# Recurrent layers and attention as two chains per slot, in separate banks and buffers, slots half a round apart

**Trace summary.** How to read it: one execution, slowest core, us unless ns; L and a number is a source line. 1 busy time by engine, 2 the same in 40 slices (tenths; PEclk the granted TensorE clock), 3 DMA queues, 4 the chain that set the end, 5 groups by cost and what they waited for, 6 DMA issues and landing times. The chain is left out here.

```text
span 1800.2 us, 31454 instructions
## 1 busy us (share of the span) xinstructions
PE 1633.8 (91%) x10634; PEld 1223.1 (68%) x10634; DVE 1448.3 (80%) x3408; ACT 1222.9 (68%) x2368; POOL 689.2 (38%) x873
## 2 busy tenths in 40 slices
PE   4898998989989898998989989899998989989896
PEld 2576776857667586776867768576675867768575
DVE  3698787887878888787887878878787887878875
ACT  2758667586776767668676675867768686675853
POOL 1243442425434243342524424253343534425243
PEclk8999999999999999999999999999999999999998
DMA  2001000010100101000010100101001010000000
GB/s 83 19 1 42 7 30 19 1 41 6 36 10 6 35 6 41 6 17 29 0 41 6 31 16 0 41 6 41 6 11 30 6 41 6 23 24 1 13 1 12
DMA packets 57646, 35.54 MB, mean 20 GB/s; under 512 B 2944, under 2 KB 53376, under 8 KB 57600
## 3 DMA queue, kind: packets, MB, share of 16 engines
q1 hardware_dynamic: 55728, 33.76, 6.3%
q10 hardware_dynamic: 1872, 1.19, 0.2%
HBM read 26.48 MB, written 8.45 MB: 19 GB/s over the span
## 5 line engine op out<-in xcount | busy, mean ns | idle before, releaser
L917 POOL TENSOR_TENSOR HTL<-HT,HTH 128x512 fp32r<-128x512 f32 x160 | 206.2, 1289 | 394.2 <-DVE HTH L1135 306.0
L923 POOL TENSOR_TENSOR XN<-XT,HT 128x512 f32<-128x512 f32 x160 | 222.3, 1389 | 120.8 <-ACT XT L766 120.8
L902 POOL TENSOR_TENSOR VE<-MV,EPSILON 128x4 f32<-128x4 f32 x128 | 35.0, 273 | 566.3 <-DVE MV L1012 566.3
L763 ACT ACTIVATE XT<-P,BRZ 128x512 f32<-128x512 f32 x160 | 110.4, 690 | 171.6 <-PE P L543 171.4
L503 PE MATMUL P<-HTH,WHHH 128*128 128x512 f32 x480 | 215.1, 448 | 0.0
L504 PE MATMUL P<-HTH,WHHL 128*128 128x512 f32 x480 | 189.3, 394 | 0.0
L1108 DVE SCALAR_TENSOR_TENSOR T<-P,BHH,XT 128x512 f32<-128x512 f32 x160 | 119.0, 744 | 79.1 <-ACT XT L763 79.1
L748 ACT ACTIVATE SC<-SC 128x512 f32<-128x512 f32 x256 | 146.7, 632 | 48.8 <-DVE SC L1062 48.1
L522 PEld LDWEIGHTS P<-A,H 128*128 128x128 f32 x1280 | 164.2, 191 | 15.4 <-ACT H L776 3.5
L1062 DVE TENSOR_TENSOR SC<-P,ADJT 128x512 f32<-128x512 f32 x256 | 162.8, 684 | 11.9 <-PE P L465 11.9
L522 PE MATMUL P<-A,H 128*128 128x128 f32 x1280 | 168.9, 275 | 0.0
(11 more groups left out here) (117 smaller groups left out, 4205.4 us busy)
## 6 DMA issues: line engine op xcount, KB each, us to landing
XIN<-in_x SPq DMA_DIRECT2D x32, 256.0 KB, 2.8
ADJ<-in_adj SPq DMA_DIRECT2D x32, 256.0 KB, 2.8
CAP<-cap_dram SPq DMA_DIRECT2D x32, 256.0 KB, 3.2
out<-OUT SPq DMA_DIRECT2D x32, 256.0 KB, 2.3
SC<-in_w2t ACTq DMA_DIRECT2D x1, 320.0 KB, 3.5
SC<-in_wiht ACTq DMA_DIRECT2D x1, 192.0 KB, 3.8
SC<-in_whht ACTq DMA_DIRECT2D x1, 192.0 KB, 4.9
W<-in_w ACTq DMA_DIRECT2D x2, 64.0 KB, 4.8
```

The lines of the kernel that those rows point to most:

```text
L917: pool.tensor_tensor(S.HTL[:, :, :], S.HT[:, :, :], S.HTH[:, :, :].bitcast(F32), ALU.subtract).then_inc(S.s_htl, 1)
L923: pool.tensor_tensor(S.ZH[:, :, :], S.ZG[:, :, :], S.HT[:, :, :], ALU.mult)\
```

**Timings so far.**

| | before |
|---|---|
| time, median of 3 (lowest to highest) | 1793.5 us (1792.66 to 1796.12) |
| span of the profiled execution | 1800.2 us |
| PE (TensorE matmul) busy | 1633.8 us, 91%, 10634 instructions |
| PEld (weight loads) busy | 1223.1 us, 68% |
| DVE (VectorE) busy | 1448.3 us, 80%, 3408 instructions |
| ACT (ScalarE) busy | 1222.9 us, 68%, 2368 instructions |
| POOL (GpSimd) busy | 689.2 us, 38%, 873 instructions |

**Task.**

```python
h = relu(layernorm(x));  x = x + L0(h)   # softmax((h W) h^T * adj, masked keys) h
h = relu(layernorm(x));  x = x + L1(h)   # 8 heads of 16: xt = h W + b; tanh((xt C) xt^T * adj) xt
h = relu(layernorm(x));  x = x + L2(h) * mask
h = relu(layernorm(x));  x = x + adj @ (h W3) + bias

def L2(h):                               # A = (adj != 0)
    for l in range(5):
        agg = A^T @ (h @ weight[l])
        gi = agg @ w_ih.T + b_ih;  gh = h @ w_hh.T + b_hh
        r = sigmoid(i_r + h_r);  z = sigmoid(i_z + h_z)
        n = tanh(i_n + r * h_n)
        h = (1 - z) * n + z * h
    return h
```

**Change tried.** Each slot's four banks are divided: G0 and G1 belong to the recurrent layers, C and D to attention, heads and convolution. Gates, candidates, residual rows and the adjacency get buffers of their own (`R`, `ZG`, `ZH`, `H3`, `XB`, `ADJC`), so a slot's recurrent layers run beside attention and heads of its next group, and three copies are added or moved (`keep_rows`, `keep_adj`, `features_natural` on DVE). Gate r and gate z take turns in G1, r first; the candidate is built in G0: hidden part, `reset` in place, then the input part accumulates on top, which drops `n_input`. `n_share` computes (z-1)*n in one operation, which drops `one_minus_z`. Both warm-up stages are dropped, transposes of the head features become four matmuls with `W1R`, the heads' scores are weighed for one graph over two banks at once (128x1024), and the small `COUNT` copy is dropped. All engines get new orders; in PE's the second slot stands about half a round behind the first, and the pipeline has six rounds unrolled ahead of its loop instead of three.

```diff
-LAG = 2
+LAG = 5
-        self.P = [psum(f"P{n}_{b}", [128, GROUP, 128], F32) for b in range(4)]
+        self.PP = psum(f"P{n}", [128, 4, GROUP, 128], F32)
+        self.P = [self.PP[:, b] for b in range(4)]
+        self.G0, self.G1, self.C, self.D = self.P
...
-            def keep_warm(S, i):
-                pe.matmul(S.P[0][:, :, :], W0[:, :], S.HAT[:, :, :], start=True, stop=True)
-            def keep_warm_late(S, i):
-                pe.matmul(S.P[3][:, :, :], W0[:, :], S.HAT[:, :, :], start=True, stop=True)
...
-            def turn_head_features(S, i):
-                for t, bank in ((0, S.P[0]), (1, S.P[3])):
-                    for b in range(GROUP):
-                        last = pe.transpose(bank[:, b, :], S.XT[:, t, b, :], IDENT[:, :])
+            def head_features_natural(S, i):
+                pe.wait_ge(S.s_yl, TILES * PAIR * i + PAIR)
+                for b in range(GROUP):
+                    last = pe.matmul(S.D[:, b, :], S.HAT[:, b, :], W1R[:, :], start=True, stop=True)
...
+            def reset_high(S, i, l):
+                pe.wait_ge(S.s_hth, LAYERS * i + l + 1)
+                after(pe, S.s_zg, LAYERS * i + l)
+                hidden_high(S.G1, 0, S)
+            def reset_low(S, i, l):
+                pe.wait_ge(S.s_htl, LAYERS * i + l + 1)
+                pe.matmul(S.G1[:, :, :], WHHH[:, 0, :], S.HTL[:, :, :], start=False, stop=False)
+            def reset_input(S, i, l):
+                pe.wait_ge(S.s_agh, LAYERS * i + l + 1)
+                ... two matmuls into G1 (VH, VL with AGH)
+            def reset_input_low(S, i, l):
+                pe.wait_ge(S.s_agl, LAYERS * i + l + 1)
+                ... one matmul into G1 (VH with AGL), s_r_ps
+            def candidate_hidden(S, i, l):
+                pe.wait_ge(S.s_agl, LAYERS * i + l + 1)
+                pe.wait_ge(S.s_htl, LAYERS * i + l + 1)
+                ... three matmuls into G0, s_n_ps
+            def update(S, i, l):
+                pe.wait_ge(S.s_r, LAYERS * i + l + 1)
+                ... six matmuls into G1, s_z_ps
+            def candidate_input(S, i, l):
+                pe.wait_ge(S.s_t, LAYERS * i + l + 1)
+                ... three matmuls onto G0 (start=False), s_in_ps
...
             def reset(S, i, l):
-                dve.scalar_tensor_tensor(out=S.T[:, :, :], in0=S.P[1][:, :, :],
+                dve.scalar_tensor_tensor(out=S.G0[:, :, :], in0=S.G0[:, :, :],
                                          scalar=BHH[:, 2:3], in1=S.R[:, :, :], ...)
-            def one_minus_z(S, i, l): ...
-            def n_input(S, i, l): ...
             def n_share(S, i, l):
-                dve.tensor_tensor(S.Q[:, :, :], S.NG[:, :, :], S.OMZ[:, :, :], ALU.mult)
+                dve.scalar_tensor_tensor(out=S.Q[:, :, :], in0=S.ZG[:, :, :], scalar=1.0,
+                                         in1=S.NG[:, :, :], op0=ALU.subtract, op1=ALU.mult)
+            def keep_adj(S, i): ... dve.tensor_copy(S.ADJC[:, :, :], S.ADJT[:, :, :])
+            def keep_rows(S, i): ... dve.tensor_copy(S.XB[:, :, :], S.XA[:, :, :])
+            def features_natural(S, i): ... dve.tensor_tensor(S.XN[...], S.D[:, :, :], B1R[...], ALU.add)
...
             def one_round(n):      # PE, part of the new order
+                at(aggregate, first, n - 4, 4)
+                at(attend, second, n - 3)
+                at(reset_low, first, n - 4, 4)
+                at(scores, first, n - 3, 3)
+                at(turn_new, second, n - 4, 1)
+                at(reset_input, first, n - 4, 4)
+                at(candidate_hidden, first, n - 4, 4)
+                at(reset_input_low, first, n - 4, 4)
+                at(turn_heads, first, n - 3, 0)
+                at(aggregate, second, n - 4, 2)
...
```

More of the change, by code:

```diff
@@ L341, in one_round @@
             def one_round(n):
[L343 to L350, removed]
+                at(next_cap, first, n - 1)
+                at(next_cap, second, n - 2)
+                at(store, second, n - 4)
+                at(next_adj, second, n - 2)
+                at(next_x, first, n - 1)
+                at(next_adj, first, n - 1)
+                at(store, first, n - 3)
+                at(next_x, second, n - 1)
             pipeline(sp, one_round)
@@ new lines, in one_round @@
+                at(reset_high, second, n - 4, 1)
+                at(similarities, second, n - 3)
+                at(reset_input, first, n - 4, 3)
+                at(head_features_natural, first, n - 3)
+                at(aggregate, second, n - 4, 1)
+                at(reset_low, second, n - 4, 1)
+                at(reset_input_low, first, n - 4, 3)
+                at(scores, first, n - 3, 0)
+                at(candidate_hidden, first, n - 4, 3)
+                at(reset_input, second, n - 4, 1)
@@ new lines, in one_round @@
+                at(reset_input_low, second, n - 4, 1)
+                at(update, first, n - 4, 3)
+                at(scores, first, n - 3, 1)
+                at(candidate_input, first, n - 4, 3)
+                at(candidate_hidden, second, n - 4, 1)
+                at(update, second, n - 4, 1)
+                at(candidate_input, second, n - 4, 1)
+                at(heads, first, n - 3, 0)
+                at(turn_new, first, n - 4, 3)
+                at(reset_high, first, n - 4, 4)
+                at(turn_e, second, n - 3)
@@ new lines, in one_round @@
+                at(reset_high, second, n - 4, 2)
+                at(turn_adj, second, n - 3)
+                at(heads, first, n - 3, 1)
+                at(update, first, n - 4, 4)
+                at(turn_heads, first, n - 3, 1)
+                at(reset_low, second, n - 4, 2)
+                at(candidate_input, first, n - 4, 4)
+                at(reset_input, second, n - 4, 2)
+                at(reset_input_low, second, n - 4, 2)
+                at(candidate_hidden, second, n - 4, 2)
+                at(turn_ha, second, n - 3, 1)
@@ new lines, in one_round @@
+                at(update, second, n - 4, 2)
+                at(turn_new, first, n - 4, 4)
+                at(head_features, second, n - 3, 0)
+                at(candidate_input, second, n - 4, 2)
+                at(head_features, second, n - 3, 1)
+                at(turn_h2, first, n - 3)
+                at(head_features_c, second, n - 3, 0)
+                at(reset_high, first, n - 3, 0)
+                at(aggregate, first, n - 3, 0)
+                at(turn_new, second, n - 4, 2)
+                at(reset_low, first, n - 3, 0)
@@ new lines, in one_round @@
+                at(scores, second, n - 3, 0)
+                at(reset_input_low, second, n - 4, 3)
+                at(candidate_hidden, second, n - 4, 3)
+                at(candidate_input, first, n - 3, 0)
+                at(update, second, n - 4, 3)
+                at(candidate_input, second, n - 4, 3)
+                at(scores, second, n - 3, 1)
+                at(turn_ha, first, n - 2, 0)
+                at(conv, first, n - 4)
+                at(turn_new, first, n - 3, 0)
+                at(reset_high, first, n - 3, 1)
@@ new lines, in one_round @@
+                at(conv_out, first, n - 4)
+                at(aggregate, first, n - 3, 1)
+                at(heads, second, n - 3, 0)
+                at(reset_low, first, n - 3, 1)
+                at(turn_new, second, n - 4, 3)
+                at(inter, first, n - 2)
+                at(reset_input, first, n - 3, 1)
+                at(scores, second, n - 3, 2)
+                at(similarities, first, n - 2)
+                at(reset_input_low, first, n - 3, 1)
+                at(aggregate, second, n - 4, 4)
@@ new lines, in one_round @@
+                at(candidate_hidden, first, n - 3, 1)
+                at(scores, second, n - 3, 3)
+                at(reset_high, second, n - 4, 4)
+                at(update, first, n - 3, 1)
+                at(turn_heads, second, n - 3, 0)
+                at(reset_low, second, n - 4, 4)
+                at(reset_input, second, n - 4, 4)
+                at(candidate_input, first, n - 3, 1)
+                at(reset_input_low, second, n - 4, 4)
+                at(heads, second, n - 3, 1)
@@ new lines, in one_round @@
+                at(candidate_hidden, second, n - 4, 4)
+                at(update, second, n - 4, 4)
+                at(turn_new, first, n - 3, 1)
+                at(turn_heads, second, n - 3, 1)
+                at(candidate_input, second, n - 4, 4)
+                at(aggregate, first, n - 3, 2)
+                at(reset_high, first, n - 3, 2)
+                at(reset_low, first, n - 3, 2)
+                at(turn_e, first, n - 2)
+                at(reset_input, first, n - 3, 2)
+                at(turn_new, second, n - 4, 4)
@@ new lines, in one_round @@
+                at(attend, first, n - 2)
+                at(reset_input_low, first, n - 3, 2)
+                at(candidate_hidden, first, n - 3, 2)
+                at(turn_h2, second, n - 3)
+                at(update, first, n - 3, 2)
```

(242 more changed lines are left out.)

827 lines of the change are left out of this document (251 added, 576 removed).

**Outcome.** Change in run time: -5.0%.

| | before | after |
|---|---|---|
| time, median | 1794.81 us | 1706.64 us |
| ratio, 95% interval | | 0.9501 [0.9483, 0.9519] |
| span of the profiled execution | 1800.2 us | 1706.7 us |

The account below looks back on a forecast made before the run. TensorE was taken to bound the kernel, staying the longest engine: 15.5 rounds of 97 us plus 150 for the ends make 1654, less some 7, say 1650 us; 8 times in 10 between 1570 and 1755.

Parts of the forecast that it names:

- TensorE sets the round, by turns, and the second chain fills its waits: Whole round: TensorE busy 10.00 of 10 us in recurrent layers, 7.63 among heads, where the other group's recurrent layers fill holes.
- 93 was forecast: TensorE's work in a round: 101 us before, about 93 us once the warm-up matmuls are dropped.
- The warm-ups are 7.9 us a round that simply go: Warm-up matmuls on TensorE: dropping them takes 63.5 + 62.9 us, or 7.9 a round, off its work.
- The interleaved order keeps TensorE 96% busy, a round of 97 us: Whole round: with about 93 us of work, TensorE about 96% busy gives 97 us, 13 less than 110.
- 15.5 rounds and 150 us for the ends: Whole run: second slot half a round behind makes 15.5 rounds of 97, plus 150 for last round, first loads and drain.
- The 7 us taken off for the profiled execution: End of the sum: some 7 us subtracted from 1654 because the profiled execution is above the median.
- The drop of VectorE's operations leaves it at 78 us: VectorE in a round: 91 us, less 14.4 for two dropped operations per layer, plus about 3 net for copies: about 78.
- The rival, a ring of hand-offs between the engines that makes a layer 21 us long: Recurrent layers: shared gate bank and in-place candidate lengthen the chain; round 113 us, time about 1895 us; slower given 0.15.

**Why the prediction was right, and where it was 57 us off.**

The forecast was faster, 1650 us in a range of 1570 to 1755; it took 1706.64 us, 0.9501 of the time before. The direction and the place were right, the size of one term was not. A round, read from one slot's stores of its results, fell from 109.2 to 100.7 us.

*The main cause of the gain* is that a slot's recurrent layers run beside the heads of its next group, which fills TensorE's waits. The dropped work is not the cause by itself: the old kernel without its warm-up matmuls took 1843.7 us, 2.5% longer than with them, and with VectorE's 1-z operation and count copy dropped as well 1843.35 us. Its round was then 111.8 us, in which TensorE stood idle for 13.7 us. In the new kernel TensorE is idle 5.9 of 100.7 us, and it is busy 94.9 us instead of 98.1, at a granted clock of 0.99 instead of 0.95. From 1843.35 to 1706.64 us are 137 us, which come with the second chain. Not tried alone are the candidate's in-place sum in PSUM, the wider weighing of scores, the four matmuls for the head features and the new orders. The rows make the first three look small: the wider weighing took 0.4 us a round off VectorE and its tanh 0.7 off ScalarE, TensorE's work besides the warm-ups stayed as it was (101.3 less 6.6 us, then 94.9), and the in-place sum spared VectorE one operation per layer, while putting back another one of that size cost 18 us. What the orders alone are worth stays open.

*TensorE sets the round, by turns, and the second chain fills its waits.* This held. PE's idle time in a round fell from 7.9 to 5.9 us although the warm-ups no longer fill it, and its busy time from 101.3 to 94.9, where 93 was forecast. With eight warm-ups a round put back into the new kernel it took 1788.74 us: PE's 6.6 us more made the round 5.1 us longer, so most, not all, of TensorE's work is on the path.

*The warm-ups are 7.9 us a round that simply go.* They went, but this step was partly luck. Put back, they added 6.6 us, not 7.9, to PE's busy time: the rows behind the 7.9 overlap in part with those of neighbouring matmuls. And in the old kernel they were no cost. With them the granted clock was 0.978, without them 0.940 and the kernel 47 us slower. The prediction did not say that they can go only where something else keeps TensorE busy; the new order does (granted clock 0.974 without any). The Trainium skill, TensorE: Matmul & The Clock Gate, Part 1, says that the default state is throttled and activity releases the throttle. The trace agrees in this: at the end of the recurrent layers the old kernel without warm-ups waited 0.5 and then 1.7 us around one group of matmuls and was granted 0.66, while with warm-ups in that place it was granted 1.00.

*The interleaved order keeps TensorE 96% busy, a round of 97 us.* This step failed by size. PE was busy 94.9 of 100.7 us, 94.2%, and the 3.7 us over 97, times 15.5 rounds, are the 57 us of the miss (the other terms of the sum cancel); half of them are 1.9 us of busy time above the forecast 93, half are waits. What was left out of the sum is ScalarE's function table. Before, the exponentials of both slots stood in one place, among tanh operations and copies, and cost 32 table loads in all; in the new order each half of a group's exponentials stands among the other chain's sigmoid gates, and there are 122 loads of 1283 ns, 7.2 us a round more. The prediction gave ScalarE no figure for the kernel after (its 79 us are of the kernel before, where two whole rounds show 76.4); it measured 79.4. With the exponentials replaced by sigmoids, which gives another output and leaves two loads, the kernel took 1638.32 us, with PE busy 93.1 of a round of 96.3 us, 97%, as this step had it. With nothing changed but the two halves of a group's exponentials put side by side, 62 loads were left and it took 1667.87 us, round 98.4. So all loads but two are worth 68 us, and 39 of them come back when half the loads go. Part of this goes through TensorE's clock: it waited 2.6 us a round for the exponentials, and in every second round the clock stood at half speed afterwards, which made that round 1.6 us longer; with the halves side by side this is gone. The Trainium skill, ScalarE: Activation LUTs, Table sets: the hidden batching unit, says that exp and tanh share a set, that sigmoid is in another, and that calls should be batched by set. The trace agrees: a tanh after an exponential needs no load, the next sigmoid does.

*15.5 rounds and 150 us for the ends.* This held: 1706.7 less 15.5 x 100.7 is 146 us. Counted by whole rounds, the ends grew from 54 to 96 us, so that 42 of the 135 us gained in sixteen rounds are paid for the second slot's delay and the longer pipeline. The 7 us taken off for the profiled execution were not there: its span, 1706.7 us, came out at the median.

*The drop of VectorE's operations leaves it at 78 us.* It measured 82.5. Of the 4.5 us, 2.0 are that one operation kept its shape and became longer beside GpSimd (last section). The direction is right and it mattered little: one operation per layer put back, 6.5 us a round, cost 18 us of 1706.64.

*The rival, a ring of hand-offs between the engines that makes a layer 21 us long*, did not come true: the round is 100.7, not 113 us. But hand-offs do count, as ScalarE shows: it was busy 79 of 100.7 us, and 10.1 us less work on it made the round 4.4 us shorter.

**What to carry to other kernels.**

When two chains are merged onto one engine's queue, count what the merge puts between operations of a kind: here ScalarE's exponentials and sigmoids alternate, the order alone brought 90 more table loads, and taking 60 of them out again by putting the two halves side by side gave 39 us back, more than half of what the forecast missed. Whether warm-up matmuls pay depends on what else fills TensorE's waits: they gave 47 us in the old order and cost 82 us in the new one. A deeper pipeline pays its ends once, so read the round from repeating events (stores) and set the ends beside it.

**What the runs showed of the hardware.**

Some VectorE operations became longer without any change of shape. The new state of a layer, made from two SBUF tiles, before and then after (ns min/median/max):

```profile
L1141 DVE TENSOR_TENSOR HT<-OT,XN x160: 678/692/695, 93.5 to 1779.9; 128x512 f32<-128x512 f32 x160
```

```profile
L1149 DVE TENSOR_TENSOR HT<-ZH,R x160: 677/692/1765, 96.4 to 1690.9; 128x512 f32<-128x512 f32 x160
```

The median is the same, 692 ns, but the mean rose from 688 to 883. One of the long ones, beside GpSimd's timeline of the same time:

```profile
685.13 1.75 DVE L1149 TENSOR_TENSOR HT<-ZH,R 128x512 f32<-128x512 f32 x1
```

```profile
685.05 1.29 POOL L927 TENSOR_TENSOR HTL<-HT,HTH 128x512 fp32r<-128x512 f32 x1 [2.35 <-ACT HT L764]
```

GpSimd started 0.08 us earlier and took 1.29 us; VectorE's operation ended 0.54 us after it, not far from its own 0.69 us. This is no single case: of the 160, 32 took 1.56 to 1.77 us, and each of these overlapped one of GpSimd's two 128x512 operations of a layer, which had started before it; the 128 others overlapped none. Before, none of the 160 overlapped one. The Trainium skill, SBUF — State Buffer, Who interferes with whom, says that a VectorE instruction with two SBUF inputs and a GpSimd instruction that reads SBUF exclude each other, and the later one waits. The trace agrees. It comes to 2.0 us of VectorE's time a round; no run separates what it costs the kernel, and VectorE's room suggests that it is little.
